# Image 0 of a convolution and Fourier-layer kernel: input statistics interleaved with the weight set-up, its relu on one engine, the layers' scale copies moved later

## The edit

Only image 0 and the set-up are touched. The statistics of x are taken in three parts inside the chain that makes the scales; the two group sums and the root stand ahead of the weights' scaling on VectorE, TensorE and GpSimd. In image 0 ScalarE computes the relu of all four banks and VectorE none. `spectral_scales` comes after `weights_of_blocks`, behind the first layer's mixed modes. The helpers `centred`, `x_stats`, `x_mean`, `x_spread` and `x_rstd` are moved up unchanged.

```diff
@@ tensor
             pe.wait_ge(s_early, 16)
-            pe.wait_ge(s_set, SETUP_V)
             pe.sem_inc(s_mm2, HEAD_MM2)
...
             for r in range(2):
                 group_sum(0, r, 0)
+            pe.wait_ge(s_set, SETUP_V)
...
                 def conv2(u):
                     pe.wait_ge(s_relu, i * UNITS + u + 1)
-                    pe.wait_ge(s_relv, i * UNITS + u + 1)
+                    if i:
+                        pe.wait_ge(s_relv, (i - 1) * UNITS + u + 1)
@@ scalar
-                    nc.scalar.activation(hid[u % 2][:, 0:512 * RELU_SPLIT],
-                                         PS[:, bank:bank + RELU_SPLIT, :].rearrange("p a b -> p (a b)"), ACT.Relu,
+                    banks = RELU_SPLIT if i else 4
+                    nc.scalar.activation(hid[u % 2][:, 0:512 * banks],
+                                         PS[:, bank:bank + banks, :].rearrange("p a b -> p (a b)"), ACT.Relu,
                                          bias=c1b[:, 0:1]).then_inc(s_relu, 1)
@@ vector
             V.tensor_tensor(spt[:, :], beta, sp[:, :], ALU.min)
             V.drain().then_inc(s_set, 1)
+            x_stats(0, 0, 2)
             dve.wait_ge(s_sact, 1)
             V.tensor_scalar(sp[:, :], rsp[:, :], 1.0, None, ALU.add)
             V.drain().then_inc(s_set, 1)
+            x_stats(0, 2, CHUNKS)
+            x_mean()
             dve.wait_ge(s_sact, 2)
...
             V.tensor_scalar(sp[:, :], sp[:, :], 1.0 / SHRINK, None, ALU.mult)
             V.drain()
+            x_spread(0)
...
             gate = lambda a, l: a[:, LAYERS + G * l:LAYERS + G * l + G]
+            x_rstd(0)
 
             dve.wait_ge(s_w, 16)
...
                         V.tensor_scalar(wl[:, n], wl[:, n], fscale[:, 0:1], None, ALU.mult)
                     V.drain()
-                    spectral_scales()
...
-                if u + 1 < UNITS:
+                if i and u + 1 < UNITS:
                     relu(i, u + 1)
...
-            x_stats(0, 0, CHUNKS)
-            x_mean()
-            x_spread(0)
-            x_rstd(0)
             dve.wait_ge(s_rstd, 1)
...
-                relu(i, 0)
+                if i:
+                    relu(i, 0)
...
                     weights_of_blocks()
+                    spectral_scales()
@@ gpsimd
+            spread_of(0)
             pool.wait_ge(s_set, SETUP_V)
...
-            spread_of(0)
             pool.wait_ge(s_wsp, 16)
```

More of the change, by code:

```diff
@@ L897, in _, with centred, x_stats, x_mean @@
             dve.sem_inc(s_fo, HEAD_FO)
+            def centred(n, at):
+                V.tensor_copy(mean, gnps[n][:, 0:1])
+                V.drain()
+                V.tensor_tensor(mv[:, 4:5], mv[:, 0:1], mean, ALU.subtract)
+                V.drain()
+                V.tensor_tensor(mv[:, 5:6], mv[:, 4:5], mv[:, 4:5], ALU.mult)
+                V.drain()
+                V.tensor_tensor(mv[:, 3:4], mv[:, 5:6], mv[:, 1:2], ALU.add)
+                V.drain().then_inc(s_stin, 1)
+            def x_stats(image, first, last):
+                for c in range(first, last):
+                    if c % 2 == 0:
+                        dve.wait_ge(s_x[c // 2], image * LOADED + LOADED)
+                    V.bn_stats(stats[:, c, :], xt[:, c * 512:c * 512 + 512])
+                V.drain()
+            def x_mean():
+                V.bn_aggr(mv[:, 0:2], stats[:, :, :].rearrange("p a b -> p (a b)"))
+                V.drain().then_inc(s_stin, 1)
+            def x_spread(at):
+                dve.wait_ge(s_stps, at + 1)
+                centred(0, at)
+            def x_rstd(at):
+                dve.wait_ge(s_stps, at + 2)
+                V.tensor_scalar(variances, gnps[0][:, 1:6:2], EPS, None, ALU.add)
+                V.drain().then_inc(s_var, 1)
             V.memset(aboves[0:C, 0:W], 0.0)
```

## The computation

```python
def _gn(v, G=4, eps=1e-5):            # per image, 4 groups of 2 channels
    g = v.reshape(B_, G, C_ // G, H_, W_)
    return ((g - mean(g)) / sqrt(var(g) + eps)).reshape(v.shape)

def _L0_conv_ref(z, W1, b1, W2, b2):  # 3x3 taps without the centre, 8 -> 32 -> 8 channels
    h = relu(patches(z) @ W1 + b1)
    return h @ W2 + b2

def _L1_conv_ref(x, ...):             # 4 groups: lift to 10 channels, 4 Fourier layers
    for i in range(4):
        h = _spectral_conv(h, sp_w1[i], sp_w2[i]) + _gconv1x1(h, w_w[i], w_b[i])
        if i < 3:
            h = _gswish(h, betas[i])   # h * sigmoid(h * softplus(beta)) / 1.1
    return _gconv1x1(_gswish(_gconv1x1(h, fc1_w, fc1_b), betas[3]), fc2_w, fc2_b)

x = x + _L0_conv_ref(_gn(x), ...)      # x: (32, 8, 256, 256) float32
x = x + _L1_conv_ref(_gn(x), ...)
```

## The kernel as it stood

| | |
|---|---|
| three runs, us | 2044.57, 2231.89, 2313.73 (median 2231.89) |
| profiled execution, span of the slowest core, us | 2044.3 |
| spans of the 8 cores, us | 2034.7 to 2044.3 |
| granted TensorE clock, mean of each core | 0.983 to 0.987 of full |
| TensorE matmuls busy | 1951.3 us, 95% |
| ScalarE busy | 1341.0 us, 66% |
| VectorE busy | 923.5 us, 45% |
| first conv1 matmul of image 0 | 29.91 us |
| last conv2 result of image 0 starts | 77.59 us |
| first Fourier layer's pixels of image 0 start | 103.56 us |

### Its profile

The page is one execution under the profiler, slowest core; times in us unless marked ns, Lnnn a source line. Parts: engine busy times, 40 slices in busy tenths (PEclk is TensorE's granted clock), DMA queues, the critical chain, the costliest instruction groups (busy, mean ns, idle before and its releaser), DMA issues.

```text
span 2044.3 us, 66135 instructions; the slowest of 8 cores (2034.7 to 2044.3 us)
## 1 busy us (share of the span) xinstructions
PE 1951.3 (95%) x30788; PEld 776.5 (38%) x30788; DVE 923.5 (45%) x1269; ACT 1341.0 (66%) x1317; POOL 48.6 (2%) x55
## 2 busy tenths in 40 slices
PE   4799999999989999999999999999998999999998
PEld 1355532222245553222224555222223555522222
DVE  6787731222457772122256775222226677511111
ACT  1144459999724447999954442999993444499997
POOL 6100000000000000000000000000000000000000
PEclk9799999999989999999999999999999999999999
DMA  8211121221141111132032112013104111100000
GB/s 211 76 43 28 27 48 39 58 53 21 27 109 28 27 34 25 44 68 34 18 64 73 28 28 49 19 45 71 26 12 106 31 28 27 49 1 17 10 17 11
DMA packets 64267, 88.42 MB, mean 43 GB/s; under 512 B 10896, under 2 KB 60016, under 8 KB 61808
## 3 DMA queue, kind: packets, MB, share of 16 engines
q1 hardware_dynamic: 59817, 78.20, 16.7%
q10 hardware_dynamic: 4175, 5.98, 1.0%
HBM read 66.51 MB, written 17.63 MB: 41 GB/s over the span
## 4 chain that ended last, share of the span: by engine, by line
PE 90%; DVE 3%; ACT 3%; issue 2%; DVEq 1%; ACTq 0%; POOL 0%
PE PS L786 26%; PE PS L797 23%; PE PS L723 9%; PE PS L731 8%; PE PS L676 7%; PE PS L534 4%; PE PS L608 3%; PE PS L638 3%; PE PS L544 1%; PE PS L694 1%; ACT hmem L870 1%; PE PS L654 1%; PE PS L594 1%; PE PS L659 1%; ACT work L877 1%
## 5 line engine op out<-in xcount | busy, mean ns | idle before, releaser
L877 ACT ACTIVATE work<-PS 128x512 f32<-128x512 f32 x608 | 575.4, 1028 | 43.1 <-PE PS L786 43.1
L786 PE MATMUL PS<-hmem,single 32*128 32x512 f32 x4096 | 567.1, 637 | 6.7 <-ACT work L877 4.4
L786 PEld LDWEIGHTS PS<-hmem,single 32*128 32x128 f32 x4096 | 167.3, 183 | 406.5 <-ACT work L877 114.9
L797 PE MATMUL PS<-work,f2w 128*32 128x512 f32 x2432 | 297.4, 599 | 0.0
L870 ACT ACTIVATE hmem<-PS 128x2048 f32<-128x2048 f32 x132 | 248.0, 1879 | 60.1 <-PE PS L731 43.5
L851 ACT ACTIVATE gst<-PS 128x264 f32<-128x264 f32 x80 | 29.7, 425 | 387.5 <-PE PS L659 196.1
L1248 DVE SCALAR_TENSOR_TENSOR work<-PS,work 128x512 f32<-128x512 f32 x132 | 91.3, 692 | 396.8 <-PE PS L797 396.8
L1161 DVE STREAM_TRANSPOSE work<-hmem 128x2048 f32<-128x2048 f32 x108 | 238.4, 2274 | 46.3 <-ACT hmem L870 46.3
L877 ACT ACTIVATE gst<-PS 128x512 f32<-128x512 f32 (+1 forms) x256 | 249.3, 1037 | 0.0
L731 PE MATMUL PS<-late,gst 24*128 24x256 f32 x2816 | 185.7, 396 | 3.1 <-issue 2.9
L731 PEld LDWEIGHTS PS<-late,gst 24*128 24x128 f32 x2816 | 130.9, 184 | 100.1 <-issue 80.1
(11 more groups left out here) (148 smaller groups left out, 1436.7 us busy)
## 6 DMA issues: line engine op xcount, KB each, us to landing
work<-in_x SPq DMA_DIRECT2D x161, 128.0 KB, 2.5
wspec<-in_spec_w SPq DMA_DIRECT2D x96, 90.0 KB, 2.1
hmem<-x_d SPq DMA_DIRECT2D x16, 528.0 KB
x_d<-work SPq DMA_DIRECT2D x64, 128.0 KB, 3.7
wspec<-in_spec_w SPq DMA_DIRECT2D x96, 60.0 KB, 2.1
single<-blockw_d SPq DMA_DIRECT2D x4, 768.0 KB, 5.1
work<-x_d SPq DMA_DIRECT2D x48, 64.0 KB
wspec<-x_d SPq DMA_DIRECT2D x48, 64.0 KB
```

The lines of the kernel that those rows point to most:

```text
L786: mm = nc.tensor.matmul(PS[:, fc_bank(p, r), :], block_w[32 * r:32 * r + 32, k, g, :], unit(u)[32 * r:32 * r + 32, g, :], start=True, stop ...
L797: mm = nc.tensor.matmul(PS[32 * c:32 * c + 32, bank, :], f2w[:, k, g, :], act(p)[:, c, :], start=first, stop=not first, tile_position=(0, ...
L877: nc.scalar.activation(act(p)[:, strips, :], PS[:, bank:bank + (3 if rest else 1), :], ACT.Silu).then_inc(s_silu, 1)
```

## Forecast, written ahead of the run

VectorE was taken to set the pace in the first 110 us, the only part changed. Gains of 5 + 3.5 + 2 - 0.4, about 10 us, from the profiled 2044.3 us gave 2034 us, range 2024 to 2046 us.

## Timing with the edit

New time over old: 0.9971, so close to no change.

| | before | after |
|---|---|---|
| time, median of 20 executions, us | 2050.94 | 2042.91 |
| after over before, ratio | | 0.9971, interval 0.9960 to 0.9981 |
| profiled execution, slowest core, us | 2044.3 | 2035.2 |
| median of the 8 cores in it, us | 2038.7 | 2030.0 |

The ratio is a gain of 0.29%, or 0.0029 x 2050 = 5.9 us (3.9 to 8.2). The medians lie 8.0 us apart. In some executions the cores of one die show a lower granted clock and the time is longer (2079.11 us after, with four cores at 0.95 to 0.97); the medians count these and the ratio does not, so the ratio is the measure.

What follows compares the result with a forecast made beforehand.

Steps and rivals of the forecast that it cites:

- The statistics inside the scale chain: Set-up before the first conv1: statistics fill waits for ScalarE, first operand write at about 23 instead of 28.04 us, 5 us gained.
- The relu off VectorE: Image 0's eight units: VectorE loses a relu of 0.75 us each, worth about 3.5 us in the first five.
- ScalarE's relu of four banks: Last three units of image 0: ScalarE becomes the path, its relu takes 2 us instead of 1.54, leaving about nothing gained.
- The scale copies: Before image 0's last aggregation: 3.60 us of copies leave, giving up to 3.9 us, counted as 2 us.
- This halving: Image 0's first modes: up to 3.9 us counted as 2, since an "issue" stop like image 3's 5.8 us may appear.
- The cost in the new place: Behind `weights_of_blocks`: the copies delay the transposes by 2.2 us, of which about 0.4 us reaches TensorE.
- The sum of 10 us: Whole kernel: 5 + 3.5 + 2 - 0.4, about 10 us gained, giving 2034 us, 0.5% less.
- The stop as a rival: A 5.8 us "issue" stop and a ScalarE-paced relu through all units outweigh the gain: about 2047 us; no separate chance given.

## Review

### Why the direction was right and the sizes were not

**The outcome.** The kernel took 0.29% less time (5.9 us, interval 3.9 to 8.2). In the profiles the gain is made in the first 125 us: the first Fourier layer's column transforms start at 122.9 instead of 128.3 us, and at 123.3 instead of 129.95 in a second pair of profiles. The main cause is the place of the scale copies of layers 1 to 3: moved from ahead of the last aggregation of statistics to behind the first layer's mixed modes, they no longer hold up TensorE, whose wait for the aggregation fell from 4.4 to 0.5 us on every core. With these copies alone put back, the stretch from the last conv1 matmul to the first mix grew from 26.25 to 30.4 us, and that from the first conv1 to the column transforms by 3.5 us. The statistics alone put back cost 1.95 us up to there, the relu alone split again 0.9 us. The three come to about 6.4 us, where the two pairs of profiles show 5.4 and 6.65.

**The statistics inside the scale chain: 5 us forecast, 1.9 measured.** This step failed. The prediction put the first operand write at about 23 us, "when the operands should also have landed". They had not. The root came 5.5 us earlier, at 21.61 us, but the write came at 25.87, after 2.52 us of waiting for rows of x (1.52 to 4.13 us over the cores, where no core waited for them before). The bound went from the chain of arithmetic to the loads. A part of that may be the change's own: the first statistics waited 1.71 us for x, and ScalarE's logarithm, behind which ScalarE issues loads of those rows, moved from 11.92 to 12.54 us in the median core. Whether these loads set the rest of the wait was not tried. The 1.9 us that were gained did reach the column transforms.

**The relu off VectorE: 3.5 us forecast, about 1.5 measured in the units.** The term was 0.75 us for each of five units in which VectorE sets the pace. It left out what GpSimd does to VectorE: GpSimd's products of the spectral weights run from about 31 to 55 us, and in the changed kernel two of VectorE's operand operations take 2.4 to 2.7 us beside them and 0.98 us without. With the products of nine of the ten channels left out, the eight units fell from 43.6 to 36.45 us, and the whole relu on ScalarE was then worth 2.75 us. That the saving is small beside the products because a lighter VectorE still meets the same 24 us of them fits these numbers, and is not shown beyond them. The forecast that ScalarE's relu of four banks takes 2 us was right (1.97); that it costs about nothing at the end was nearly so (0.35 us of the first modes).

**The scale copies: 2 us less 0.4 forecast, 3.05 less 0.55 measured between the kernels, 3.5 net with the copies put back.** The prediction named up to 3.9 us, which is what TensorE's wait lost (4.4 to 0.5 us), and halved it for fear of TensorE stops of "issue" (waits for nothing that the profile shows) as in image 3. This halving failed: in image 0's first modes after the change such stops came to 0 to 1.5 us on a core, and to at most 1.7 in a second profile. The prediction also left out the clock. TensorE spent 17.1 us at 1.2 GHz around this stretch before (median core), 10.2 and 13.7 in two profiles after the change, and 17.1 with the copies back. Where the copies stood in the old place and a core still spent only 10.2 us at 1.2 GHz, the first modes took 27.0 to 27.5 us instead of 29.2 to 30.9. So this stretch was 2 to 3 us longer where the clock stayed low longer; how much of the gain comes from the shorter wait and how much from the clock, no run separates. The cost in the new place, 0.4 us forecast, was 0.55 us by the two profiles.

**The level and the sum: 2034 us forecast, 2042.9 measured.** The sum of 10 us was 1.7 times the 5.9. The rest is the level: the sum was taken from the profiled execution, 2044.3 us, which is at the level of the lowest of three runs, while the median of 20 was 2050.94. Taken against that median, 2034 us asks for 17 us. That the range of 2024 to 2046 us holds the measured time says little: it is nearly four times as wide as the gain.

**The stop as a rival.** The prediction's way to the other side was that stops of several microseconds take the gain back. In the first modes of image 0 they did not; behind the first 125 us they or something like them may. In two profiles of the unaltered changed kernel the time behind the column transforms was 1908.3 and 1916.1 us (median core). The kernel with only the statistics put back started its transforms 3.45 us earlier than the kernel before and was still 0.24% slower as a whole. What places these later losses remains open, and so does how much of the 5.9 us is the program's for certain: a second comparison of the same two kernels gave a ratio of 0.9990 (0.9974 to 1.0005), which is not clear of no gain.

### What to carry to other kernels

When a chain of arithmetic is shortened, look for what was hidden behind it: here loads of x became the next bound after 2 of 5 us. Before halving a term for a stop seen elsewhere, price both cases: the wait of TensorE that the copies caused was 3.9 us, and the stops took back 1.7 us at most. Beside idle time of TensorE read the granted clock behind it, core by core: here cores with the same wait differed by 2 to 3 us in the same stage. And for a change worth 0.3%, compare the stages that it touches, by the median of the cores and in more than one profile, since the rest of the program moves the total by as much.

### What the runs showed that was not expected

- Leaving out GpSimd's products for nine channels shortened the eight units by 7.1 us, more than the whole change gained, although no other engine waits for their result there.
- The changed kernel, unaltered, took 1908.3 and 1916.1 us behind the column transforms in two profiles (median core), while these transforms started within 0.4 us of each other.
- With the copies in the old place, the first modes took 27.0 to 27.5 us on the cores that spent 10.2 us at the lower clock and 29.2 to 30.9 us on those that spent 17.1 us or more there.
